# Splitting the 400 features of the MLP layers into chunks of 128, 16, 128 and 128 instead of four of 100

### Which function is being tuned?

```python
B, F, E = (512, 39, 16)
MLP_DIMS = [2 * 741 * E, 400, 400, 400]
...
x_con = jnp.concatenate([_bilinear_all(xe, Wb1), _bilinear_all(x_sen, Wb2)], axis=1)
h = x_con
for w, b, g, be in ((mw0, mb0, g0, be0), (mw1, mb1, g1, be1), (mw2, mb2, g2, be2)):
    h = jax.nn.relu(_bn(h @ w.T + b, g, be))      # mean and variance over the batch
return h @ mw3.T + mb3
```

### What was edited?

The features are cut at 0, 128, 256 and 384 into chunks of 128, 128, 128 and 16, and the short one takes the second place in the order (`WIDE`, `AT`). Its weights are laid out three times, at partitions 0, 32 and 64, with zeros between, and the low part is copied over the second. Its activations are written as high part at 0 and 32 and as low part at 64, so that one matmul over 80 partitions does its three passes; a layer has 40 matmuls. The order of the matmuls is another, as the diff shows. In the normalisation the mean is subtracted with the other sign, and one multiply by -1 is gone. `stats`, `mean_var`, `norm`, `affine` and `w3` have 128 partitions, and the other users of `CH` use `WIDE[c]`.

```diff
-CH = HIDDEN // OC
+SHORT = 1
+WIDE = [P, HIDDEN % P, P, P]
+AT = [0, HIDDEN - HIDDEN % P, P, 2 * P]
+STACK = 32
+STACKED = 2 * STACK + WIDE[SHORT]
...
-                for c in range(OC - 1):
+                for c in (0, 2):
                     pool.wait_ge(act_ready, OC * layer + c + 1)
-                    pool.tensor_tensor(feat_lo[0:CH, layer, c, :], feat[0:CH, layer, c, :],
-                                       feat_hi[0:CH, layer, c, :].bitcast(fp32), ALU.subtract).then_inc(act_lo_ready, 1)
+                    pool.tensor_tensor(feat_lo[:, layer, c, :], feat[:, layer, c, :],
+                                       feat_hi[:, layer, c, :].bitcast(fp32), ALU.subtract).then_inc(act_lo_ready, 1)
 
...
-                dve.tensor_tensor(mlp_lo[0:CH, layer, :, :], mlp_raw[0:CH, layer, :, :],
-                                  mlp_hi[0:CH, layer, :, :].bitcast(fp32), ALU.subtract).then_inc(mlp_lo_ready, 1)
+                dve.tensor_tensor(mlp_lo[:, layer, :, :], mlp_raw[:, layer, :, :],
+                                  mlp_hi[:, layer, :, :].bitcast(fp32), ALU.subtract).then_inc(mlp_lo_ready, 1)
+                dve.wait_ge(mlp_lo_ready, 2 * layer + 1)
+                low = slice(STACK, STACK + WIDE[SHORT])
+                dve.tensor_copy(mlp_hi[low, layer, SHORT, :], mlp_lo[low, layer, SHORT, :].bitcast(fp32)).then_inc(mlp_lo_ready, 1)
...
                     act.wait_ge(norm_ready, OC * layer + c + 1)
+                    R = WIDE[c]
+                    shift, gain = norm[0:R, 4, c:c + 1], norm[0:R, 1, c:c + 1]
                     if layer < 2:
-
-                        act.activation(feat_hi[0:CH, layer, c, :], src[c][0:CH, :], ACT.Relu,
-                                       bias=norm[:, 4, c:c + 1], scale=norm[:, 1, c:c + 1]).then_inc(act_hi_ready, 1)
+                        if c == SHORT:
+                            act.activation(feat_hi[STACK:STACK + R, layer, c, :], src[c][0:R, :], ACT.Relu, bias=shift,
+                                           scale=gain).then_inc(stack_ready, 1)
+                        act.activation(feat_hi[0:R, layer, c, :], src[c][0:R, :], ACT.Relu, bias=shift, scale=gain).then_inc(act_hi_ready, 1)
                         if c + 1 < OC:
                             root(c + 1)
-                    act.activation(feat[0:CH, layer % 2, c, :], src[c][0:CH, :], ACT.Relu,
-                                   bias=norm[:, 4, c:c + 1], scale=norm[:, 1, c:c + 1]).then_inc(act_ready, 1)
+                    act.activation(feat[0:R, layer % 2, c, :], src[c][0:R, :], ACT.Relu, bias=shift, scale=gain).then_inc(act_ready, 1)
...
                 def scale_and_shift(c):
-                    col = lambda q: norm[:, q, c:c + 1]
-                    bias, gain, beta = (affine[:, 3 * layer + q, c:c + 1] for q in range(3))
+                    R = WIDE[c]
+                    col = lambda q: norm[0:R, q, c:c + 1]
+                    bias, gain, beta = (affine[0:R, 3 * layer + q, c:c + 1] for q in range(3))
                     dve.wait_ge(var_ready, OC * layer + c + 1)
                     if layer >= 1:
                         dve.wait_ge(act_ready, OC * (layer - 1) + c + 1)
-                    dve.tensor_scalar(col(2), mean_var[:, c, 0:1], bias, bias, ALU.add, ALU.subtract).then_inc(dve_chain, 1)
+                    dve.tensor_scalar(col(2), bias, mean_var[0:R, c, 0:1], bias, ALU.subtract, ALU.subtract).then_inc(dve_chain, 1)
                     chain[0] += 1
                     dve.wait_ge(root_ready, OC * layer + c + 1)
                     link(dve.reciprocal(col(0), col(0)))
-                    dve.tensor_scalar(col(1), col(0), gain, None, ALU.mult).then_inc(dve_chain, 1)
-                    chain[0] += 1
-                    link(dve.tensor_scalar(col(3), col(0), gain, -1.0, ALU.mult, ALU.mult))
-                    dve.tensor_scalar(col(4), col(2), col(3), beta, ALU.mult, ALU.add).then_inc(norm_ready, 1)
+                    link(dve.tensor_scalar(col(1), col(0), gain, None, ALU.mult))
+                    dve.tensor_scalar(col(4), col(2), col(1), beta, ALU.mult, ALU.add).then_inc(norm_ready, 1)
 
                 for c in range(OC):
                     if layer < 2 or c < 2:
@@ -975,9 +986,13 @@
                         statistics(c + 1)
                     scale_and_shift(c)
                 if layer < 2:
+                    R = WIDE[SHORT]
+                    dve.wait_ge(act_ready, OC * layer + SHORT + 1)
+                    dve.tensor_tensor(feat_hi[2 * STACK:STACKED, layer, SHORT, :], feat[0:R, layer, SHORT, :],
+                                      feat_hi[0:R, layer, SHORT, :].bitcast(fp32), ALU.subtract).then_inc(stack_ready, 1)
                     dve.wait_ge(act_ready, OC * (layer + 1))
-                    dve.tensor_tensor(feat_lo[0:CH, layer, OC - 1, :], feat[0:CH, layer, OC - 1, :],
-                                      feat_hi[0:CH, layer, OC - 1, :].bitcast(fp32), ALU.subtract).then_inc(last_lo_ready, 1)
+                    dve.tensor_tensor(feat_lo[:, layer, OC - 1, :], feat[:, layer, OC - 1, :],
+                                      feat_hi[:, layer, OC - 1, :].bitcast(fp32), ALU.subtract).then_inc(last_lo_ready, 1)
...
-                    return pe.matmul(dst[c][0:CH, :], weights[0:CH, layer, k, c * CH:(c + 1) * CH],
-                                     inputs[0:CH, layer, k, :], start=start, stop=stop)
-
-                pe.wait_ge(mlp_lo_ready, layer + 1)
-                for k in range(OC // 2):
-                    pe.wait_ge(act_hi_ready, OC * layer + k + 1)
-                    for c in range(OC):
-                        product(k, c, mlp_hi, feat_hi, start=(k == 0))
-                        product(k, c, mlp_lo, feat_hi)
-                for k in range(OC // 2):
-                    pe.wait_ge(act_lo_ready, (OC - 1) * layer + k + 1)
-                    for c in range(OC):
-                        product(k, c, mlp_hi, feat_lo)
+                    R = STACKED if k == SHORT else P
+                    return pe.matmul(dst[c][0:WIDE[c], :], weights[0:R, layer, k, AT[c]:AT[c] + WIDE[c]],
+                                     inputs[0:R, layer, k, :], start=start, stop=stop)
+
+                def high(k, c):
+                    product(k, c, mlp_hi, feat_hi, start=(k == 0))
+                    product(k, c, mlp_lo, feat_hi)
+
+                pe.wait_ge(mlp_lo_ready, 2 * layer + 2)
+                pe.wait_ge(act_hi_ready, OC * layer + 1)
                 for c in range(OC):
-                    for k in range(OC // 2, OC):
-                        if c == 0:
-                            pe.wait_ge(act_hi_ready, OC * layer + k + 1)
-                        product(k, c, mlp_hi, feat_hi)
-                        product(k, c, mlp_lo, feat_hi)
-                    for k in range(OC // 2, OC):
-                        if c == 0 and k < OC - 1:
-                            pe.wait_ge(act_lo_ready, (OC - 1) * layer + k + 1)
-                        elif c == 0:
-                            pe.wait_ge(last_lo_ready, layer + 1)
-                        last = product(k, c, mlp_hi, feat_lo, stop=(k == OC - 1))
-                    last.then_inc(h_ready, 1)
+                    high(0, c)
+                pe.wait_ge(act_lo_ready, 2 * layer + 1)
+                for c in range(OC):
+                    product(0, c, mlp_hi, feat_lo)
+                pe.wait_ge(act_hi_ready, OC * layer + 3)
+                for c in range(OC):
+                    high(2, c)
+                pe.wait_ge(stack_ready, 2 * layer + 2)
+                for c in range(OC):
+                    product(SHORT, c, mlp_hi, feat_hi)
+                for c in range(OC):
+                    if c == 0:
+                        pe.wait_ge(act_lo_ready, 2 * layer + 2)
+                    product(2, c, mlp_hi, feat_lo)
+                    if c == 0:
+                        pe.wait_ge(act_hi_ready, OC * layer + 4)
+                    high(3, c)
+                    if c == 0:
+                        pe.wait_ge(last_lo_ready, layer + 1)
+                    product(3, c, mlp_hi, feat_lo, stop=True).then_inc(h_ready, 1)
...
+def columns(v):
+
+    out = np.zeros((P, OC), v.dtype)
+    for c in range(OC):
+        out[0:WIDE[c], c] = v[AT[c]:AT[c] + WIDE[c]]
+    return out
+
+
+def stacked(w):
+
+    out = np.zeros((P, OC, HIDDEN), w.dtype)
+    for k in range(OC):
+        for at in (0, STACK, 2 * STACK) if k == SHORT else (0,):
+            out[at:at + WIDE[k], k, :] = w[AT[k]:AT[k] + WIDE[k], :]
     return out
...
-        "w12": np.concatenate([get(n).T.reshape(OC, CH, HIDDEN).transpose(1, 0, 2) for n in ("mw1", "mw2")], axis=1),
-        "w3": get("mw3").reshape(OC, CH).T,
+        "w12": np.concatenate([stacked(get(n).T) for n in ("mw1", "mw2")], axis=1),
+        "w3": columns(get("mw3").reshape(-1)),
         "b3": get("mb3").reshape(1, 1),
-        "affine": np.stack([get(f"{n}{l}").reshape(OC, CH).T for l in range(3) for n in ("mb", "g", "be")], axis=1),
```

(32 more changed lines are left out.)

### What does the profiler show before the change?

How to read it: one execution, slowest core, us unless ns; L and a number is a source line. 1 busy time by engine, 2 the same in 40 slices (tenths; PEclk the granted TensorE clock), 3 DMA queues, 4 the chain that set the end, 5 groups by cost and what they waited for, 6 DMA issues and landing times.

```text
span 497.2 us, 6630 instructions
## 1 busy us (share of the span) xinstructions
PE 481.9 (97%) x2612; PEld 456.4 (92%) x2612; DVE 349.9 (70%) x324; ACT 214.1 (43%) x203; POOL 118.9 (24%) x102
## 2 busy tenths in 40 slices
PE   7999779999999999999999999999999999999997
PEld 5889679999999999999999999999999999999762
DVE  6778395857777966758649786768778785772565
ACT  5854334324444453344444533453334524250564
POOL 7787788887810000000000000000000000000230
PEclk9999889999999999999999999999999999999999
DMA  8378967344487545235899695234874652310000
GB/s 203 89 237 245 305 218 243 86 158 134 132 256 227 176 161 160 95 131 189 280 308 317 237 288 162 95 118 141 240 207 132 204 167 87 119 57 1 0 2 0
DMA packets 36186, 82.12 MB, mean 165 GB/s; under 512 B 6034, under 2 KB 9628, under 8 KB 36061
## 3 DMA queue, kind: packets, MB, share of 16 engines
q1 hardware_dynamic: 29729, 74.07, 47.1%
q10 hardware_dynamic: 3744, 7.01, 4.0%
q0 software_dynamic: 2688, 0.69, 1.3%
HBM read 70.68 MB, written 6.88 MB: 156 GB/s over the span
## 4 chain that ended last, share of the span: by engine, by line
PE 85%; DVE 5%; SPq 4%; ACT 2%; DMA 2%; issue 1%; ACTq 0%; DVEq 0%
PE looked L1079 13%; PE looked L1080 12%; PE looked L1081 12%; PE distance L1079 12%; PE distance L1081 12%; PE distance L1080 12%; PE looked L1047 2%; DMA opC<-blocks 2%; PE looked L1165 1%; DVE stats L951 1%; PE looked L1010 1%; DVE feat_lo L930 1%; SPq L466 1%; SPq L467 1%; SPq L498 1%
## 5 line engine op out<-in xcount | busy, mean ns | idle before, releaser
L927 DVE TENSOR_TENSOR w_lo<-w_raw,w_hi 128x1600 fp32r<-128x1600 f32 (+2 forms) x49 | 80.7, 1646 | 94.7 <-ACT w_hi L687 94.7
L1079 PE MATMUL looked<-w_hi,feat_hi 128*128 128x400 f32 (+1 forms) x364 | 128.6, 353 | 7.9 <-DVE feat_lo L930 4.5
L687 ACT ACTIVATE w_hi<-w_raw 128x1600 fp32r<-128x1600 f32 (+2 forms) x48 | 67.0, 1395 | 158.3 <-PE distance L1081 147.7
L1080 PE MATMUL looked<-w_lo,feat_hi 128*128 128x400 f32 (+1 forms) x364 | 126.1, 346 | 0.0
L1081 PE MATMUL looked<-w_hi,feat_lo 128*128 128x400 f32 (+1 forms) x364 | 126.0, 346 | 0.0
L1079 PE MATMUL distance<-w_hi,feat_hi 128*128 128x400 f32 (+1 forms) x364 | 125.3, 344 | 0.0
L1081 PE MATMUL distance<-w_hi,feat_lo 128*128 128x400 f32 (+1 forms) x364 | 125.2, 344 | 0.0
L1080 PE MATMUL distance<-w_lo,feat_hi 128*128 128x400 f32 (+1 forms) x364 | 124.8, 343 | 0.0
L553 POOL DMA_INDIRECT rows_b<-in_emb,table_row x84 | 109.1, 1299 | 25.6 <-issue 25.3
L930 DVE TENSOR_TENSOR feat_lo<-feat,feat_hi 128x2048 fp32r<-128x2048 f32 (+2 forms) x49 | 101.1, 2064 | 1.4 <-ACT feat_hi L689 1.1
L561 POOL TENSOR_TENSOR feat_lo<-feat,feat_hi 100x512 fp32r<-100x512 f32 x6 | 7.8, 1292 | 337.5 <-ACT feat L718 337.5
(11 more groups left out here) (147 smaller groups left out, 301.2 us busy)
## 6 DMA issues: line engine op xcount, KB each, us to landing
w_raw<-in_w SPq DMA_DIRECT2D x30, 800.0 KB, 4.5
w_raw<-in_w SPq DMA_DIRECT2D x20, 600.0 KB, 3.8
opB<-blocks SPq DMA_DIRECT2D x30, 256.0 KB, 4.5
opC<-blocks SPq DMA_DIRECT2D x7, 768.0 KB, 7.3
opB<-blocks SPq DMA_DIRECT2D x9, 512.0 KB, 6.1
blocks<-emb_t ACTq DMA_DIRECT2D x7, 512.0 KB, 6.3
opB<-blocks SPq DMA_DIRECT2D x2, 1024.0 KB, 9.8
blocks<-proj_t ACTq DMA_DIRECT2D x7, 256.0 KB, 5.3
```

Source lines behind the costliest of these rows:

```text
L687: act.activation(w_hi[0:R, s, 0:T, :], w_raw[0:R, s, 0:T, :], ACT.Copy).then_inc(w_hi_ready, 1)
L927: dve.tensor_tensor(w_lo[0:R, s, 0:T, :], w_raw[0:R, s, 0:T, :], w_hi[0:R, s, 0:T, :].bitcast(fp32), ALU.subtract).then_inc(w_lo_ready, 1)
L1079: pe.matmul(out, hi, w_hi[0:R, s, q, :], start=start, stop=False)
L1080: pe.matmul(out, hi, w_lo[0:R, s, q, :], start=False, stop=False)
```

### How long did it take before?

| | |
|---|---|
| median of 3 runs | 499.16 us (498.67 to 499.79) |
| the profiled execution | 498.98 us, span 497.2 us |
| TensorE matmul busy | 481.9 us (97% of the span) |
| VectorE busy | 349.9 us (70%) |
| ScalarE busy | 214.1 us (43%) |
| first statistics of the normalisations | at 463.59 us |
| granted TensorE clock, 430 to 498 us | 1.00 in each stretch |

### What was predicted before the run?

The last 34 us were taken to count, with TensorE waiting for VectorE's and ScalarE's normalisations: 499.16 - 0.5 (third layer's links) + 0.1 (delay ahead of it) is 498.8 us, range 498.0 to 499.8.

### What happened to the run time?

The edit cost 0.57% of the run time.

| | before | after |
|---|---|---|
| median of 8 runs | 499.14 us (498.67 to 499.79) | 502.17 us (500.22 to 502.96) |
| the profiled execution, span | 498.98 us, 497.2 us | 501.97 us, 500.2 us |
| first statistics of the normalisations | 463.59 us | 463.68 us |
| output activation starts | 494.90 us | 497.89 us |

The ratio is 1.0057, with a 95% interval of 1.0044 to 1.0070: the kernel is slower, by about 3.0 us. Up to the first statistics the two profiled executions differ by 0.09 us, so the loss lies behind it. It has three parts, read from where the statistics of each layer's first chunk start: 10.98, 11.06 and 9.27 us before, 12.32, 12.33 and 9.56 us after.

The account below looks back on a forecast made before the run.

Parts of the forecast that it names:

- One link less in each normalisation: VectorE's normalisations: one small operation goes, about 0.13 us a chunk on the path; 0.5 us kept only in the third layer.
- The short chunk's additional activation on ScalarE: Layers one and two: the third chunk starts about 0.5 us late, using up the 0.5 us of four saved links.
- Eight products fewer a layer: TensorE: 1.85 us saved a layer becomes idle time, about 1 us waiting for the third chunk; later statistics about 0.1 us late.
- The strongest way to the other side: TensorE's 1 us gaps halve its clock for about 16 products, 3.7 us more, 502.5 us; slower by over 0.2% given 0.11.

### Why was the prediction wrong?

The forecast was 498.8 us, between 498.0 and 499.8, no change to speak of; the kernel took 502.17 us, 3.0 us more than before and not 0.3 us less. **The main cause is a collision that the forecast did not see.** The change gives VectorE one more subtraction a layer, the low part of the 16-feature chunk, and four matmuls over 80 partitions, the stacked products, wait for it. It began 0.04 us after GpSimd had begun its own subtraction, both reading SBUF, and took 1.79 to 1.80 us instead of 0.69 us in each of the two 400 by 400 layers, and TensorE waited 0.80 us for it each time. With that subtraction moved to GpSimd, so that no two overlap, 1.06 and 1.07 us a layer came back, 2.1 of the 3.0 us. This is a comparison of two kernels that both have nine matmuls whose result is not used in TensorE's waits of the last layer; these keep the clock up and give back the 0.7 us that its fall costs. With both, the kernel was no longer clearly slower than before (ratio 1.0013, 0.9994 to 1.0033).

The two subtractions met because of their place in the order. The inputs of VectorE's were there from 469.98 us in the first layer, but it stands behind the normalisation of the fourth chunk, which ended at 471.98 us, just when GpSimd's began (471.97 us). Whether an earlier place on VectorE would avoid the collision was not tried.

That it is a collision and not a slow instruction is shown by a kernel in which GpSimd waits with its subtraction until VectorE's is done: there the same instruction took 0.68 us, and VectorE's next one, which then began during GpSimd's 1.28 us, took 1.18 us. In both cases VectorE ended 0.55 to 0.56 us after GpSimd had ended. The Trainium skill has this rule, in SBUF — State Buffer, section "Who interferes with whom": a VectorE instruction with two SBUF inputs contends with a GpSimd instruction that reads SBUF, the ports they share are an exclusive lock, and the order of issue decides which of the two is blocked. The trace agrees, with 1.79 us against 0.68 us; it was the later one that took longer each time. The 0.55 us behind GpSimd's end is 0.14 us less than the instruction takes alone, so not quite all of it is held up. VectorE's statistics, which read PSUM, were not held up behind a GpSimd subtraction in the kernel before:

```profile
467.62 1.29 POOL L561 TENSOR_TENSOR feat_lo<-feat,feat_hi 100x512 fp32r<-100x512 f32 x1 [328.90 <-ACT feat L718]
467.65 0.69 DVE L951 BATCH_NORM_STATS2 stats<-tail 100x6 f32<-100x512 f32 x1
```

Point by point, the forecast's steps:

- *One link less in each normalisation, 0.13 us a chunk.* Right. The shift starts 0.25 us behind the multiply where it was 0.37 us, and the last layer, which has this change and the other chunk widths but no additional activation, went from 9.27 us to 8.83 us with the clock's fall (0.73 us) taken off, 0.44 us less. The forecast had 0.5 us less.
- *The short chunk's additional activation on ScalarE delays the root for the third chunk's variance by about 0.5 us, which uses up the saved links.* Right in kind, a little small in size: the root came 0.69 us after the variance was there (0.04 us in the kernel before), and with that activation, the second high part of the short chunk, left out a layer was 0.61 to 0.63 us shorter.
- *Eight products fewer a layer turn into idle time of TensorE, and each later statistics start about 0.1 us late, four stacked and three or four other products after the third chunk's eight.* This is the step that failed. It took the stacked products to be ready when TensorE reached them, and gave the subtraction that they wait for no time. The first layer's statistics-to-statistics stretch was forecast at 11.06 us and measured at 12.32 us; with the collision taken away it was 11.26 us, so all but 0.2 us of the miss is this one term, the wait for the subtraction, which the sum put at nothing.
- *The strongest way to the other side: gaps of 1 us in the layers lower TensorE's clock and cost 3.7 us, 502.5 us in all.* This did not happen: the gaps were there (0.85 and 0.80 us), and the clock stayed at 1.00 in both layers. That 502.5 us lies close to the measured time is chance. But the clock fell in the last layer, which the sum did not price: 2.69 us for the last four matmuls instead of 1.96 us. With nine unused matmuls in TensorE's waits of that layer the clock stayed up and the four took 1.82 us.

The end stretch, from the first statistics of the normalisations to the output activation, is 2.90 us longer in the profile of the kernel after (34.21 against 31.31 us). Worked out from its parts, one a layer, each from the layer's first statistics on (12.32, 12.33 and 9.56 us against 10.98, 11.06 and 9.27 us), this is: collision +2.15 (12.32 and 12.33 less 11.26 and 11.24), additional activation +1.24 (11.26 and 11.24 less 10.63 twice), clock +0.73, links and shorter product work in the two layers -0.78, link in the last layer -0.44. The -0.78 is what is left over in the two layers and was not measured by itself. What decides when the clock falls stays open: it fell ahead of the last matmul in the profiles of all three kernels that have the change and no unused matmuls, in none of the three with them, and not in the one of before, where TensorE's waits in the last layer are 0.48 and 0.73 us and not 1.33 and 0.62 us.

### What carries over to other kernels?

When a change gives VectorE an instruction with two SBUF inputs, look on the timeline for what GpSimd does at that moment, and not only for how long a like instruction takes elsewhere: the price is nearly the rest of GpSimd's instruction, here 1.1 us more for an operation of 0.7. Moving a wait may only hand the collision to the next instruction; giving both operations to one engine, in the order in which they are needed, removed it. And at the end of a kernel, where TensorE works in short bursts between waits, the last matmuls may run at half clock, as they did here: compare the same few matmuls in both chains.

### What did the runs show of the hardware?

- A VectorE subtraction of two SBUF tiles took 0.68 to 0.69 us alone, on 16 as on 128 partitions; beside a GpSimd subtraction that had begun before it, it lasted until 0.55 to 0.56 us after GpSimd's end, whether it had begun 1.24 us (1.79 us in all) or 0.62 us (1.18 us) before that end.
- GpSimd's subtraction of 512 columns took 1.26 us on 16 partitions and 1.29 us on 128. The short chunk saves nothing in such operations, nor in activations (0.77 us against 0.78 us) or statistics (0.68 us against 0.70 us); it only saves matmuls.
- Gaps of 0.85 and 0.80 us in one layer of products left TensorE's granted clock at 1.00. In the last layer, with waits of 1.33 and 0.62 us around bursts of 1.02 us, it fell from 1.00 to 0.50 at about 496 us; with nine unused matmuls in those waits it stayed at 1.00.
